# A decoder layer: the MLP's second product makes rows, and VectorE copies both transposed halves in cross attention

**Trace summary.** How to read it: one execution, slowest core, us unless ns; L and a number is a source line. 1 busy time by engine, 2 the same in 40 slices (tenths; PEclk the granted TensorE clock), 3 DMA queues, 4 the chain that set the end, 5 groups by cost and what they waited for, 6 DMA issues and landing times.

```text
span 1324.0 us, 51199 instructions
## 1 busy us (share of the span) xinstructions
PE 1206.6 (91%) x19272; PEld 821.5 (62%) x19272; DVE 1145.4 (87%) x3001; ACT 985.9 (74%) x1912; POOL 712.2 (54%) x1258
## 2 busy tenths in 40 slices
PE   6999999977899998999999999998999988999998
PEld 4666667655677777777777777776455544444443
DVE  5999999976999999998888888885587888999997
ACT  3999999974888888888888888886444435666665
POOL 5555555522466666654443444435433425777776
PEclk8999999996999999999999999998999997999999
DMA  7200000000000000000000000000000000000000
GB/s 177 72 3 3 3 3 4 3 2 2 3 3 3 2 3 2 3 7 14 18 15 17 14 14 17 14 11 3 0 1 0 0 1 10 19 21 21 19 20 23
DMA packets 26107, 18.92 MB, mean 14 GB/s; under 512 B 3904, under 2 KB 23344, under 8 KB 25904
## 3 DMA queue, kind: packets, MB, share of 16 engines
q1 hardware_dynamic: 25024, 15.83, 4.4%
q10 hardware_dynamic: 880, 0.17, 0.1%
HBM read 11.80 MB, written 4.19 MB: 12 GB/s over the span
## 4 chain that ended last, share of the span: by engine, by line
PE 44%; issue 19%; POOL 19%; DVE 10%; ACT 5%; POOLq 1%; DVEq 1%; DMA 0%; ACTq 0%; SPq 0%
PE SS L1199 4%; PE PB L1205 4%; PE B L1008 4%; PE B L1199 4%; PE SS L986 4%; PE SS L1205 4%; DVE negm L747 3%; PE PB L262 3%; PE PB L582 2%; ACT QKT L735 2%; PE B L563 2%; POOL r L892 2%; POOL rstd L467 2%; POOL rstdc L845 2%; DVE QKT L824 2%
## 5 line engine op out<-in xcount | busy, mean ns | idle before, releaser
L747 DVE TENSOR_REDUCE negm<-SS 128x8 bf16<-128x1024 f32 (+1 forms) x256 | 302.2, 1180 | 36.9 <-PE SS L520 35.1
L884 POOL TENSOR_TENSOR r<-r,mvc 128x256 f32<-128x256 f32 x64 | 39.2, 613 | 216.6 <-DVE mvc L832 216.6
L528 PE MATMUL SS<-mT,sel 32*128 32x128 bf16 (+1 forms) x2048 | 150.9, 223 | 0.4 <-ACT T L664 0.4
L532 PE MATMUL SS<-QKT 32*128 32x128 f16 (+1 forms) x2048 | 143.6, 216 | 0.0
L520 PE MATMUL SS<-QKT 32*128 32x128 f16 (+1 forms) x2048 | 100.9, 215 | 18.3 <-DVE negm L747 11.5
L532 PEld LDWEIGHTS SS<-QKT 32*128 32x128 f16 (+1 forms) x2048 | 110.1, 112 | 0.1
L1240 POOL TENSOR_TENSOR P<-P 128x512 f32<-128x512 f32 x64 | 81.0, 1266 | 51.7 <-ACT P L1225 51.7
L528 PEld LDWEIGHTS SS<-mT,sel 32*128 32x128 bf16 (+1 forms) x2048 | 106.4, 111 | 1.8 <-ACT T L664 1.0
L520 PEld LDWEIGHTS SS<-QKT 32*128 32x128 f16 x2048 | 71.9, 92 | 46.3 <-DVE negm L747 30.7
L1225 ACT ACTIVATE P<-B,gate 128x128 f32<-128x128 f32 x256 | 69.7, 384 | 35.8 <-PE B L1199 35.8
L1225 ACT ACTIVATE P<-SS,gate 128x128 f32<-128x128 f32 x256 | 69.5, 381 | 24.6 <-PE SS L1199 22.5
(11 more groups left out here) (220 smaller groups left out, 3762.5 us busy)
## 6 DMA issues: line engine op xcount, KB each, us to landing
out_dram<-O SPq DMA_DIRECT2D x64, 64.0 KB, 1.5
cx<-in_ctx SPq DMA_DIRECT2D x32, 120.0 KB, 2.1
mask_rows<-in_mask_Bx1xS2x_bk SPq DMA_DIRECT2D x1, 960.0 KB, 11.1
X<-in_x SPq DMA_DIRECT2D x2, 256.0 KB, 3.1
w_f<-in_L_xattn_ffW SPq DMA_DIRECT2D x2, 256.0 KB, 3.1
gb<-in_L_xattn_g SPq DMA_DIRECT2D x3, 64.0 KB, 5.0
gb<-in_L_xattn_b SPq DMA_DIRECT2D x3, 64.0 KB, 5.3
id<-in_c_ident SPq DMA_DIRECT2D x1, 64.0 KB, 1.9
```

Source lines behind the costliest of these rows:

```text
L528: pe.matmul(SS[0:nkt, 2 + j % 2, h, :], sel[r, NG * bt + h, 0:nkt], mT[r, :], start=True, stop=False)
L532: mm = pe.matmul(SS[0:nkt, 2 + j % 2, h, :], QKT[r, p, bt, 1, h, 0:nkt], QKT[r, p, bt, 0, h, :], start=False, stop=True)
L747: v.tensor_reduce(negm[:, 2 * u:2 * u + 2, NG * b:NG * b + NG], SS[:, 0:2, :, 0:nk], AX, ALU.max, negate=True).then_inc(pa["max"].sem, 1)
```

**Starting point.**

- time, median of three runs: 1323.87 us (1321.71 to 1325.39)
- profiled execution, its own time: 1325.87 us
- its span in the trace: 1324.0 us
- busy over the span: PE 1206.6 us (91%), VectorE 1145.4 (87%), ScalarE 985.9 (74%), GpSimd 712.2 (54%)
- 400 to 500 us, in self attention: PE 90.38 us, VectorE 94.62, ScalarE 83.89, GpSimd 66.77
- 700 to 880 us, in cross attention: PE 166.90 us, VectorE 148.62, ScalarE 155.24, GpSimd 80.94
- 940 to 1010 us, in the MLP: PE 67.67 us, VectorE 55.37, ScalarE 35.03, GpSimd 28.32

**Reference program.**

```python
x = x + _L0_attn_ref(_layernorm(x, axis=-1), ...)        # latent attention, 16 heads, causal
x = x + _L0_xattn_ref(_layernorm(x, axis=-1), ctx_1024, mask, ...)
x = x + _L0_ffn_ref(_layernorm(x, axis=-1), ...)         # 16 experts, the top 6 of a token weighted

# _L0_xattn_ref(x, enc_output, mask, ...)
def mha(q_in, k_in, qW, wW, oW, mask=None):              # keys and values are the same product
    q = (q_in @ qW).reshape(b, l, HEAD_DIM, N_HEADS)
    k = (k_in @ wW).reshape(b, m, HEAD_DIM, N_HEADS)
    s = jnp.einsum('bldn,bmdn->blmn', q, k)
    if mask is not None:
        s = jnp.where(mask, -1000000000.0, s)
    w = jax.nn.softmax(s / math.sqrt(HEAD_DIM), axis=2)
    return jnp.einsum('blmn,bmdn->bldn', w, k).reshape(b, l, HEAD_DIM * N_HEADS) @ oW
x = layer_norm(x + mha(x, x, q1W, w1W, o1W), g1, b1)
x = layer_norm(x + mha(x, enc_output, q2W, w2W, o2W, mask=mask), g2, b2)
h = jax.nn.gelu(x @ ffW1 + ffb1, approximate=False)
x = layer_norm(x + h @ ffW2 + ffb2, g3, b3)
```

**Patch.** In the MLP the second product takes the activations `hT` as weights and `w_f2` as the moving operand, in 16 matmuls of 128 columns (four sequences times four chunks of the hidden width), and so makes rows, in two buffers by turns (`out2`). The eviction to `oT` and the transposes back are gone. The bias `ffb2` is added ahead of time to the bias row `gb[:, 3]` of the normalization in front of the MLP, and its part in the first product is taken out of `b_f1`. From the step after the first on, the row transposes of the next group write `B1f` and stand behind the router's product.

In cross attention VectorE, not ScalarE, copies `B0h` to `QKT` as well. In both attentions the transposes of the head outputs (`OTt`) and the output product (`wo`) move from the first half of a step to the end of the step before, around the transpose of the maxima, which now writes a part of `SS` in place of `B3`.

```diff
+        SSm = SS[:, 0, 0, 0:64].bitcast(BF16)
 # pe_pair
-                if tran is not None:
-                    pe.wait_ge(pa["OT"].sem, pa["OT"].at(2 * tran + 2))
-                    for c in range(4):
-                        mm = pe.transpose(B2[:, c * 128:(c + 1) * 128],
-                                          OT[:, c // 2, c % 2 * 128:(c % 2 + 1) * 128], id32[:])
-                    mm.then_inc(pa["OTt"].sem, 1)
                 slot(0)
...
-                if outp is not None:
-                    s = outp
-                    pe.wait_ge(pa["OTT"].sem, pa["OTT"].at(s + 1))
-                    pe.wait_ge(pa["took"].sem, pa["took"].at(s))
-                    for b in range(2):
-                        mm = pe.matmul(B3[:, b * 128:(b + 1) * 128], OTT[:, b, :], w_o[:, 2 if cross(-3) else 1, :],
-                                       start=True, stop=True)
-                    mm.then_inc(pa["wo"].sem, 1)
                 slot(1)
...
                     mm.then_inc(pa["qkB_ps"].sem, 1)
+                if vals is not None:
+                    pe.wait_ge(pa["OT"].sem, pa["OT"].at(2 * vals + 2))
+                    for c in range(4):
+                        mm = pe.transpose(B2[:, c * 128:(c + 1) * 128],
+                                          OT[:, c // 2, c % 2 * 128:(c % 2 + 1) * 128], id32[:])
+                    mm.then_inc(pa["OTt"].sem, 1)
                 if score is not None:
                     s = score
                     pe.wait_ge(pa["max"].sem, pa["max"].at(4 * s + 4))
-                    if outp is not None:
-                        pe.wait_ge(pa["took"].sem, pa["took"].at(outp + 1))
+                    pe.transpose(SSm, negm[:].rearrange("t j r -> t (j r)"), idb[:]).then_inc(pa["mT_ps"].sem, 1)
+                if tran is not None:
+                    s = tran
+                    pe.wait_ge(pa["OTT"].sem, pa["OTT"].at(s + 1))
+                    pe.wait_ge(pa["took"].sem, pa["took"].at(s))
                     if norm is not None:
                         pe.wait_ge(pa["xnT"].sem, pa["xnT"].at(norm + 1))
-                    pe.transpose(B3m, negm[:].rearrange("t j r -> t (j r)"), idb[:]).then_inc(pa["mT_ps"].sem, 1)
+                    for b in range(2):
+                        mm = pe.matmul(B3[:, b * 128:(b + 1) * 128], OTT[:, b, :], w_o[:, 2 if cross(-2) else 1, :],
+                                       start=True, stop=True)
+                    mm.then_inc(pa["wo"].sem, 1)
 # act_pair
-                    act.activation(mT[:], B3m, ACT.Copy).then_inc(pa["mT"].sem, 1)
-                if proj is not None:
+                    act.activation(mT[:], SSm, ACT.Copy).then_inc(pa["mT"].sem, 1)
+                if proj is not None and not cross(2):
                     s = proj
                     act.wait_ge(pa["qkB_ps"].sem, pa["qkB_ps"].at(s + 1))
 # dve_pair, between the copy to QKT that was there and bn_aggr to mvc
+                if proj is not None and cross(2):
+                    v.wait_ge(pa["qkB_ps"].sem, pa["qkB_ps"].at(s + 1))
+                    v.wait_ge(pa["ST"].sem, pa["ST"].at(4 * s - 4))
+                    v.tensor_copy(QKT[:, p, 1].rearrange("r t g k -> r (t g k)"),
+                                  B0h.rearrange("r t g k -> r (t g k)")).then_inc(pa["qkB"].sem, 1)
 # mlp_pe_step
-            if runs(1):
+            early = isinstance(s, int) and s < 1
+            def rows():
                 pe.wait_ge(f["y"].sem, f["y"].at(s + 2))
-                pe.wait_ge(f["l"].sem, f["l"].at(s - 3))
                 pe.wait_ge(f["yT"].sem, f["yT"].at(s + 1))
+                if runs(-3):
+                    pe.wait_ge(f["t"].sem, f["t"].at(s - 2))
                 for b in range(QW):
-                    mm = pe.transpose(B0[:, b * 128:(b + 1) * 128], yb[:, q, b, :], id32[:])
+                    mm = pe.transpose((B0 if early else B1f)[:, b * 128:(b + 1) * 128], yb[:, q, b, :], id32[:])
                 mm.then_inc(f["yT_ps"].sem, 1)
-            if runs(-1):
-                pe.wait_ge(f["o"].sem, f["o"].at(s))
-                pe.wait_ge(f["r"].sem, f["r"].at(s - 1))
-                for b in range(QW):
-                    mm = pe.transpose(B3[:, b * 128:(b + 1) * 128], oT[:, q, b * 128:(b + 1) * 128], id32[:])
-                mm.then_inc(f["b_ps"].sem, 1)
+            if runs(1) and early:
+                rows()
...
+            if runs(1) and not early:
+                rows()
             if runs(0):
-                pe.wait_ge(f["o"].sem, f["o"].at(s))
-                for c in range(NHC):
-                    pe.wait_ge(f["h"].sem, f["h"].at(NHC * s + c + 1))
-                    mm = pe.matmul(B2[:], w_f2[:, c, :], hT[:, p, c, :], start=(c == 0), stop=(c == NHC - 1))
+                pe.wait_ge(f["r"].sem, f["r"].at(s - 1))
+                for b in range(QW):
+                    for c in range(NHC):
+                        if b == 0:
+                            pe.wait_ge(f["h"].sem, f["h"].at(NHC * s + c + 1))
+                        mm = pe.matmul(out2[p][:, b * 128:(b + 1) * 128], hT[:, p, c, b * 128:(b + 1) * 128],
+                                       w_f2[:, c, :], start=(c == 0), stop=(c == NHC - 1))
                 mm.then_inc(f["o_ps"].sem, 1)
 # mlp_act_step
-            if runs(0):
-                act.wait_ge(f["o_ps"].sem, f["o_ps"].at(s + 1))
-                act.wait_ge(f["b_ps"].sem, f["b_ps"].at(s - 1))
-                act.activation(oT[:, p, :], B2[:], ACT.Identity, bias=b_f2[:, 0:1]).then_inc(f["o"].sem, 1)
 # mlp_dve_step
-                v.wait_ge(f["b_ps"].sem, f["b_ps"].at(s))
-                v.tensor_tensor(rb[:], B3[:].rearrange("t (b d) -> t b d", b=QW), Y[:, bass.ds(QW * i, QW), :],
+                v.wait_ge(f["o_ps"].sem, f["o_ps"].at(s))
+                v.tensor_tensor(rb[:], out2[1 - p].rearrange("t (b d) -> t b d", b=QW), Y[:, bass.ds(QW * i, QW), :],
                                 ALU.add).then_inc(f["r"].sem, 1)
```

More of the change, by code:

```diff
@@ L107, in decoder_kernel @@
         b_f2 = sb("b_f2", [128, 1])
-        gb = sb("gb", [128, 6, D])
+        gb = sb("gb", [128, 7, D])
         w_rt = sb("w_rt", [E, D])
@@ L164, in decoder_kernel @@
         B0h, B1 = (z.bitcast(F16).rearrange("r (t g k) -> r t g k", t=2, g=NG) for z in (B0, B1f))
-        B3m = B3[:, 0:64].bitcast(BF16)
+        SSm = SS[:, 0, 0, 0:64].bitcast(BF16)
         B3k = B3[:, 128:384].bitcast(F16)
@@ L178, in decoder_kernel @@
         s_prep2, s_prep = sem("later_weights_ready"), sem("weights_ready")
+        s_gb, s_bf, s_bfd = sem("bias_row_summed"), sem("bias_product"), sem("bias_ready")
         s_pad = sem("pair_buffers_padded")
@@ L191, in decoder_kernel @@
         s_ctx = [sem("ctx_loaded0"), sem("ctx_loaded1")]
-        NW2 = 4 + 2 + 4 + 6 + 2
+        NW2 = 4 + 2 + 4 + 7 + 2
         block = ctx.enter_context(nc.Block())
@@ L560, in rows @@
                     pe.wait_ge(pa["took"].sem, pa["took"].at(s - 5))
-                    pe.wait_ge(pa["mT"].sem, pa["mT"].at(s - 2))
                     for b in range(2):
@@ L913, in pair_loop @@
                     step(eng, p4, lambda d: cross, *(4 * t + (first + p4 + d) for d in AHEAD), None)
-        fn = ["y", "yT_ps", "yT", "h_ps", "h", "o_ps", "o", "b_ps", "r", "st", "ag", "ve", "rs", "n", "g",
+        fn = ["y", "yT_ps", "yT", "h_ps", "h", "o_ps", "r", "st", "ag", "ve", "rs", "n", "g",
               "f", "x2", "st2", "ag2", "ve2", "rs2", "n2", "t_ps", "t", "l_ps", "l"]
@@ L934, in decoder_kernel @@
         NHC = FF // 128
+        out2 = (B2[:], B3[:])
         tT = QKT[:].rearrange("r a b t g k -> r (a b t g k)").bitcast(F32)[:, 0:2 * QW * 128].rearrange(
@@ L995, in mlp_pe_step @@
                 pe.wait_ge(f["t"].sem, f["t"].at(s - 2))
[L996 to L999, removed]
+                pe.wait_ge(f["l"].sem, f["l"].at(s - 3))
                 for b in range(QW):
@@ L1012, in mlp_act_step, with rows @@
             q = 1 - p
-            if runs(1):
+            early = isinstance(s, int) and s < 1
+            def rows():
                 act.wait_ge(f["yT_ps"].sem, f["yT_ps"].at(s + 2))
                 act.wait_ge(f["h_ps"].sem, f["h_ps"].at(NHC * s))
-                act.activation(yT[:, q, :], B0[:], ACT.Copy).then_inc(f["yT"].sem, 1)
+                act.activation(yT[:, q, :], B0[:] if early else B1f, ACT.Copy).then_inc(f["yT"].sem, 1)
+            if runs(1) and early:
+                rows()
             for c in range(NHC):
@@ L1339, in _ @@
             ins.then_inc(s_prep2, 1)
+            v.tensor_tensor(gb[:, 3, :], gb[:, 3, :], gb[:, 6, :], ALU.add).then_inc(s_gb, 1)
             latent_attention(v, dve_mla, NP // 2, NP - 3)
@@ L1362, in _ @@
             pair_loop(v, dve_pair, True)
-            pair_steps(v, dve_pair, 2 * NP - 4, 2 * NP + 3)
+            pair_steps(v, dve_pair, 2 * NP - 4, 2 * NP)
+            v.wait_ge(s_bf, 1)
+            v.tensor_tensor(b_f1[:], b_f1[:], SS[:, 0, 0, 0:NHC], ALU.subtract).then_inc(s_bfd, 1)
```

(12 more changed lines are left out.)

**Estimate beforehand.** Cross attention was taken as bound by a ring of waits, the MLP by TensorE. Cross +22, MLP -12 and self attention -3 summed to +7 us, 1331 us, range 1314 to 1340 us, with chance 0.60 for slower.

**Effect.** About level: a run takes 0.48% more time than it did.

The changed kernel takes 1329.72 us (median of six runs, 1327.98 to 1333.51) against 1324.63 us for the kernel before (median of six). The ratio is 1.0048, with a 95% interval of 1.0028 to 1.0067: about half a per cent slower, inside the forecast range and close to its 1331 us.

What follows compares the result with a forecast made beforehand.

Steps and rivals of the forecast that it cites:

- Cross attention is bound by a ring: Cross attention: a chain of waits through VectorE, GpSimd and TensorE, 9.73 us a step, sets the time, not an engine's total.
- The cross term: Cross attention: VectorE's new copy stands inside the ring, 0.68 us plus 0.05, 0.73 x about 31 steps = +22 us.
- The MLP's term: MLP, bound by TensorE: -1.40 us eviction and transposes, +0.46 row transposes, +0.14 narrow passes; -0.8 x 15 steps = -12 us.
- Self attention: Self attention: output product leaves (-0.46), four transposes delay ScalarE's copy by about as much; -0.1 us a step, -3 us.
- The forecast's own rival: Self attention 0.5 us a step shorter, cross ring only +0.5 us: 1324 - class total 1312 us; chance of faster 0.20.

**Why the prediction was right.**

**The main cause.** The change joins a gain and a loss that nearly cancel. The MLP's new product gains 13.3 us (timed alone: 1312.49 against 1325.80 us), and the attentions' half loses 16.5 us (timed alone: 1342.28 us). The loss is VectorE's second copy standing ahead of the statistics that GpSimd waits for: with the copy behind these statistics the changed kernel took 1312.10 us in place of 1329.72, with the same work on the same engines; with the copy back on ScalarE it took 1312.22.

**The total is closer than its parts.** The forecast added +22 us for cross attention, -12 for the MLP and -3 for self attention to +7 us; +5.1 was measured. The traces show +16.4, -13.6 and +1.2. The loss in cross attention was set 5.6 us too high and the MLP's gain 1.6 us too low, while self attention was set 4.2 us too low, and these errors largely offset each other: the two large terms have the right sign, cause and rough size, but that 1331 us came within 2 us of the measured time is partly luck.

**"Cross attention is bound by a ring" was right.** The ring runs from VectorE's statistics through GpSimd's normalization and copy to TensorE's row transposes, and through the scores, VectorE's maxima and copies to the next statistics. Between 610 and 890 us of each trace (29 steps before, 27 after), the way from the statistics to the transposes (start to start) took 4.85 us before and 4.84 after; the way from the transposes to the statistics took 4.84 before and 5.37 after. The sums, 9.69 and, before rounding, 10.22 us, are the step. All of the loss, +0.53 us a step, lies in the half where the copy was put. The waits of cross attention between 740 and 860 us show it as well (engine line, waited for: us in total, times, longest). Before:

```profile
PEld B L563 <- POOL xn L866: 5.2, 13, 0.4
```

After:

```profile
PEld B L563 <- POOL xn L871: 11.2, 12, 0.9
PE B L563 <- POOL xn L871: 8.0, 12, 0.7
```

TensorE waited for GpSimd in every step before, which is how the ring could be read ahead of the change, and waits longer now. GpSimd itself, busy for 73.02 of 180 us, is far from full: it is its delay that counts, not its load. ScalarE's copy stands nowhere on the chain of cross attention before. ScalarE as a whole is not off it, as the forecast's words could be read: its exponentials lie on it in some steps, as in this one of before:

```profile
793.36 1.12 ACT P L664
```

**VectorE's load was not the cause.** Between 700 and 860 us VectorE was busy for 133.01 us with the copy on ScalarE, and for 140.68 us with it behind the statistics; the step was 9.66 and 9.65 us. These are the two stretches, ScalarE copying first:

```profile
700.00:860.00 160.00, 147.64 (x3428) 120.06 (x3424) 133.01 (x229) 138.30 (x233) 72.58 (x136) 1.00 0.06 15
```

```profile
700.00:860.00 160.00, 147.74 (x3429) 119.93 (x3431) 140.68 (x246) 122.71 (x217) 71.59 (x134) 1.00 0.06 15
```

They also show what relieving ScalarE was worth here: it went from 138.30 to 122.71 us of 160, and the time did not move. The Trainium skill (Perfetto Trace Analysis, "Identifying the Most-Contended Engine") advises finding the engine with the highest occupancy and optimizing it first. Ranked so among the three engines beside TensorE, before the change ScalarE (155.24 of 180 us) stood above VectorE (148.62) and GpSimd (80.94), and taking a copy off ScalarE looks like a gain; here it was none. The chain of waits named the place that mattered.

**The cross term's size was off.** The forecast took 0.68 us for the copy and 0.05 between instructions, 0.73 a step or +22 us; measured are 0.53 a step and +16.4 for 31 steps. Of the missing 0.2 us, 0.13 is how the price was read: two copies in a row start 0.60 us apart (785.96 and 786.56 in the changed kernel), since the 0.68 us of a record overlaps the next instruction. Here the distance of starts, not the length of a record, is what the instruction added to a queue without gaps. The rest, some 0.06, is that VectorE's first copy came a little sooner after the row transposes, 4.18 us in place of 4.24.

**The MLP's term was right.** The forecast subtracted the eviction and the transposes back (1.40 us), added the row transposes that lose their cover (0.46) and 0.14 for the narrow passes (each float32 matmul stands in the trace as two records, called passes here), and gave -12 us for 15 steps. The chain shows 0.48 us for the rows and 3.57 us for the 32 passes, +0.03 in place of +0.14; 15 steps gained 13.6 us. A pass takes 0.112 us in a row. The Trainium skill (TensorE: Matmul & The Clock Gate, "Back-to-back issue gap") says that in a stream of weight loads and matmuls both set the spacing, pipelined. The trace agrees that they are pipelined: the weight loads of the narrow product have records of 192 ns each, and yet the passes follow each other every 112 ns. That the loads set the spacing too, it does not show: eight passes of 512 columns with eight loads took 3.54 us, and 32 of 128 with 32 loads 3.57.

**Self attention was wrong in sign, and small.** The forecast gave the moved work -3 us: the output product leaves the chain (0.46 us a step), and four transposes of the head outputs, now ahead of the transpose of the maxima, cost about as much. The 28 steps took 260.3 us in place of 259.1, and 259.3 where only the MLP was changed: about +1 us from the move, 0.04 us a step. The transposes are on the chain now:

```profile
434.77 0.45 PE B L633 x4
435.22 0.07 PE SS L639
```

But the gain was counted as if the rest of the chain stayed, and it did not. In the chain of waits a step goes from one pair of row transposes (L563) to the next, with the projection (L582, after the change L576) between them. Before:

```profile
443.43 0.44 PE B L563 x2
...
446.46 1.10 PE PB L582 x4
447.56 0.46 PE B L594 x4
...
451.98 0.62 POOL xn L859
...
452.64 0.44 PE B L563 x2
```

After:

```profile
442.78 0.37 PE B L563 x2
...
446.00 1.12 PE PB L576 x4
...
448.37 1.05 ACT P L667
...
450.13 1.24 DVE negm L747
...
452.04 0.37 PE B L563 x2
```

In the steps shown, the part up to the end of the projection, with the transposes, grew from 4.13 to 4.34 us. The other part, from there to the next row transposes, lost the output product of 0.46 us but only went from 5.08 to 4.92. Before, it led through the output product and GpSimd's normalization; after, it leads through ScalarE's exponentials and VectorE's maxima, and between 400 and 500 us GpSimd is on the chain no more. A second path of nearly the same length stood beside the one that was shortened, and the forecast gave it no place. The forecast's own rival, 1312 us, was half right: it put the cross step at only +0.5 us (measured +0.53), but wanted 0.5 us off a step of self attention, which did not come.

In cross attention the move was worth nothing either: VectorE's wait for the output product, 10.4 us in 13 steps between 740 and 860 us before, disappeared, but with ScalarE copying the kernel with the move took 1312.22 us and the kernel without it 1312.49.

**What to carry to other kernels.**

In a software pipeline over several engines, find the ring that closes from one step to the next before moving work between engines: an engine that is busy for 83% of its time, as VectorE was in cross attention, may have room for an instruction behind the value that the next engine waits for and none ahead of it. Put the moved instruction behind whatever another engine is waiting for; here that order alone was worth 17.6 us, and the gain of the move itself was nothing, because the copy that ScalarE gave up was not on the ring. A gain read off one chain holds only until the next path of nearly that length, as self attention showed. And where a change has two halves, split the time by stages before judging it: +16 and -14 us looked like half a per cent.

**What was not expected of the hardware.**

Four times as many float32 weight loads, for 32 passes of 128 columns in place of 8 of 512, cost 0.03 us in 3.5 (3.57 against 3.54 us). And VectorE's copies of 128 x 1024 float16 elements out of PSUM have records of 0.68 us but follow each other every 0.60 us.
